# A neural-operator tower on eight cores: the lift's bias row made by a matrix product, and the column transform with its table stationary

## What was changed

Two parts.

- The lift's bias. Before, ScalarE's queue fetches fc_b's first column twice as a row of 128 single words into four partitions of the zeroed tile fc0_n. After, fc_b (3 words a partition) and a new table t_bias (an identity beside a selector of the rows 24, 56, 88, 120) are fetched by ScalarE's queue, VectorE scales the identity by the bias, two matrix products with the selector put the bias rows into PSUM, and VectorE adds them to the weights from there. Ten products of zeros ahead become three, then four.
- The column transform. Before, the data Y are the stationary side (64 columns of it) and the table of 80 columns moves, contracting over all 128 partitions; the table holds the two row halves apart. After, the table (20 columns) is stationary and 256 words of Y move, with a product for each half of 64 partitions and each of four column groups of 32. VectorE then transposes right from PSUM into Xt, without a copy to SBUF. The order of words in Y and of the partitions in the mixing's result changes with it, and the stationary side of the mixing (Xt) is read with a stride of two words.

```diff
-    over_h = np.zeros((2, HW, 4 * KR))
-    h6 = over_h.reshape(2, HW, 2, 2, MODES, 2)
+    over_h = np.zeros((2, HW, 2, 2, MODES))
...
     for i in range(2):
-        h6[i, :, 0, 0, :, i], h6[i, :, 0, 1, :, i] = cos, -sin
-        h6[i, :, 1, 0, :, i], h6[i, :, 1, 1, :, i] = sin, cos
+        over_h[i, :, 0, 0], over_h[i, :, 0, 1] = cos, -sin
+        over_h[i, :, 1, 0], over_h[i, :, 1, 1] = sin, cos
...
-    return {"t_over_w": over_w.reshape(128, J * KR), "t_over_h": over_h.reshape(128, 4 * KR),
+    return {"t_over_w": over_w.reshape(128, J * KR), "t_over_h": over_h.reshape(128, 2 * KR),
...
+            "t_bias": np.concatenate([np.eye(128), np.tile(np.arange(128) % CH == 24, (128, 1))], axis=1)}
...
-        over_w, over_h, back_h, back_w = take(J * KR), take(4 * KR), take(128), take(128)
+        over_w, over_h, back_h, back_w = take(J * KR), take(2 * KR), take(128), take(128)
...
-        F2 = T[0]
...
-        Xt = take(3 * 1280 + 256)
+        XT = take(4096)
+        Xt = [XT[:, 1024 * i:1024 * i + 1024] for i in range(4)] + [T[0][:, 1024 * i:1024 * i + 1024] for i in range(2)]
...
-        idle = Xt[:, 0:512]
+        idle, bias_t, bias_rows = XT[:, 0:512], XT[:, 512:768], XT[:, 768:896]
...
-        Y_RING, F2_RING, S_RING, Z_PAIRS = (4, 5, 6, 7), (0, 1, 2, 3), (4, 5, 6, 7), (4, 6)
+        Y_RING, F2_PAIRS, S_RING, Z_PAIRS = (4, 5, 6, 7), (0, 2), (4, 5, 6, 7), (4, 6)
...
-        WARM_FIRST = 10
+        WARM_FIRST, WARM_SECOND = 3, 4
...
-                p0 = 8 * kk + g
+                p0 = 4 * (g // 2) + 2 * kk + g % 2
...
-            pool.dma_start(biases, t["fc_b"]).then_inc(biases_loaded, 16)
...
             pe.wait_ge(idle_ready, 1)
             for n in range(WARM_FIRST):
+                mm(bank(1), idle[:, 0:128], idle, start=True, stop=True)
+            pe.wait_ge(bias_sb, 1)
+            for i in range(2):
+                m = mm(bank(2)[:, 128 * i:128 * i + 128], bias_t[:, 128:256], bias_rows, start=True, stop=True)
+            m.then_inc(bias_ps, 1)
+            for n in range(WARM_SECOND):
                 mm(bank(1), idle[:, 0:128], idle, start=True, stop=True)
             pe.wait_ge(fc0_negated, 1)
...
-                for n in range(12):
-                    tt, k = divmod(n, 4)
-                    M = 128 if tt < 2 else 64
-                    if tt == 0:
-
-                        pe.wait_ge(y_sb, l * 32 + 24 + 2 * (k + 1))
-                    if l == 0 and n in (2, 4, 6, 8):
-
-                        pe.wait_ge(y_sb, 32)
-                        if n > 2:
-                            pe.wait_ge(x_ready, 2 * (n - 2))
-                        x0(n // 2 - 1)
-                    if l and n == 0:
-                        pe.wait_ge(x_ready, l * 32 + 24)
-                    if n >= 4:
-
-                        pe.wait_ge(f2_sb, l * 12 + n - 3)
-                    for c in range(4):
+                for n in range(6):
+                    tt, k2 = divmod(n, 2)
+                    if n == 0:
+
+                        pe.wait_ge(y_sb, l * 32 + 32)
+                        if l:
+                            pe.wait_ge(x_ready, l * 32 + 24)
+                    if l == 0 and n in (1, 2, 3, 4):
+
+                        if n > 1:
+                            pe.wait_ge(x_ready, 4 * (n - 1))
+                        x0(n - 1)
+                    if n >= 2:
+
+                        pe.wait_ge(xt_sb, l * 6 + n - 1)
+                    for out_ri in range(2):
                         for ri in range(2):
-                            for p in range(0, M, 64):
-                                c0 = ((4 * k + c) * 2 + ri) * MODES * G + tt * 128 + p
-                                m = mm(bank(F2_RING[n % 4])[p:p + 64, 2 * KR * c:2 * KR * c + 2 * KR], Y[:, c0:c0 + 64],
-                                       over_h[:, 2 * KR * ri:2 * KR * ri + 2 * KR], start=ri == 0, stop=ri == 1)
+                            for q in range(4 if tt < 2 else 2):
+                                for e in range(2):
+                                    rows, t0, c0 = slice(64 * e, 64 * e + 64), MODES * (2 * ri + out_ri), (MODES * ri + 8 * tt + 2 * q + k2) * 256
+                                    m = mm(bank(F2_PAIRS[n % 2] + e)[32 * q:32 * q + MODES, 256 * out_ri:256 * out_ri + 256],
+                                           over_h[rows, t0:t0 + MODES], Y[rows, c0:c0 + 256], start=ri == 0, stop=ri == 1)
                     m.then_inc(f2_ps, 1)
 
 
                 for n in range(15):
                     tt, a = divmod(n, 5)
                     P = 128 if tt < 2 else 64
-                    pe.wait_ge(xt_sb, l * 3 + tt + 1)
+                    pe.wait_ge(xt_sb, l * 6 + 2 * tt + 2)
 
                     if n in ACT_SPREADS:
                         pe.wait_ge(a_spread, l * 6 + ACT_SPREADS[n])
@@ -913,8 +917,8 @@
                         pe.wait_ge(s_sb, l * 15 + n - 3)
                     for b in range(4):
                         for k2 in range(2):
-                            c0 = tt * 1280 + (5 * b + a) * 64
-                            lhsT = Xt[0:P, c0 + 32 * k2:c0 + 32 * k2 + 32]
+                            c0 = (5 * b + a) // 2 * 64 + (5 * b + a) % 2
+                            lhsT = Xt[2 * tt + k2][0:P, c0:c0 + 63:2]
                             o = bank(S_RING[n % 4])[32 * b:32 * b + 32, 0:2 * P].rearrange("p (q k o) -> p q k o", k=2, o=CH)
                             c1 = (2 * b + k2) * 128
                             m = mm(o[:, :, k2], lhsT, W[n % 10][0:P, c1:c1 + P], start=True, stop=True)
...
+            act.dma_start(biases, t["fc_b"]).then_inc(biases_loaded, 16)
+            act.dma_start(bias_t, t["t_bias"]).then_inc(biases_loaded, 16)
             act.dma_start(fc0_raw, t["fc0_w"]).then_inc(fc0_loaded, 16)
             act.dma_start(ones, t["t_ones"]).then_inc(ones_loaded, 16)
-            act.wait_ge(fcb_zeroed, 1)
-            for i in range(2):
-                act.dma_start(fc0_n[24:121:32, 128 * i:128 * i + 128],
-                              t["fc_b"][:, 0:1].rearrange("p o -> o p").to_broadcast([4, 128]),
-                              allow_slow_non_contiguous=True).then_inc(fc0_loaded, 16)
             act.wait_ge(ones_loaded, 16)
...
-            act.wait_ge(biases_loaded, 16)
+            act.wait_ge(biases_loaded, 32)
...
-                    dst = Y[:, k * 1280:(k + 1) * 1280].rearrange("p (k i w) -> p k i w", i=2, w=8)
-                    src = bank(Y_RING[n % 4])[:, 0:320].rearrange("p (k i w) -> p k i w", i=2, w=2)
-                    nc.scalar.activation(dst[:, :, :, 2 * u:2 * u + 2], src, ACT.Identity).then_inc(y_sb, 1)
+                    dst = Y.rearrange("p (k c i) -> p c k i", c=CH // 2, i=G)
+                    src = bank(Y_RING[n % 4])[:, 0:320].rearrange("p (c k i) -> p c k i", c=2, i=J)
+                    nc.scalar.activation(dst[:, 2 * k:2 * k + 2, :, 4 * u:4 * u + 4], src, ACT.Identity).then_inc(y_sb, 1)
...
             nc.vector.memset(idle, 0.0).then_inc(idle_ready, 1)
-            nc.vector.memset(fc0_n, 0.0).then_inc(fcb_zeroed, 1)
-            dve.wait_ge(fc0_loaded, 48)
-            nc.vector.tensor_tensor(fc0_w, fc0_raw, fc0_n, ALU.add).then_inc(fc0_summed, 1)
+            dve.wait_ge(biases_loaded, 32)
+            nc.vector.tensor_scalar(bias_rows, bias_t[:, 0:128], fc0_b, None, ALU.mult).then_inc(bias_sb, 1)
+            dve.wait_ge(fc0_loaded, 16)
+            dve.wait_ge(bias_ps, 1)
+            nc.vector.tensor_tensor(fc0_w, fc0_raw, bank(2)[:, 0:256], ALU.add).then_inc(fc0_summed, 1)
             dve.wait_ge(fc0_summed, 1)
             nc.vector.tensor_scalar(fc0_n, fc0_w, -1.0, None, ALU.mult).then_inc(fc0_negated, 1)
...
-                for n in range(12):
-                    tt, k = divmod(n, 4)
-                    M = 128 if tt < 2 else 64
-                    if n == 8:
-                        dve.wait_ge(xt_sb, l * 3 + 1)
-                    dve.wait_ge(f2_ps, l * 12 + n + 1)
-                    c0 = tt % 2 * 1280
-                    dst = F2[0:M, c0:c0 + 1280].rearrange("p (k g c) -> p k g c", g=CH // 2, c=2)
-                    src = bank(F2_RING[n % 4])[0:M, 0:8 * KR].rearrange("p (g k c) -> p k g c", g=4, c=2)
-                    nc.vector.tensor_copy(dst[:, :, 4 * k:4 * k + 4], src).then_inc(f2_sb, 1)
-                    if k == 3:
-                        dve.wait_ge(f2_sb, l * 12 + n + 1)
-                        dst = Xt[0:M, tt * 1280:(tt + 1) * 1280].rearrange("p (x k r i) -> p r x k i",
-                                                                           x=MODES, k=2, r=2)
-                        for ri in range(2):
-                            m = nc.vector.transpose(dst[:, ri], F2[0:M, c0 + 640 * ri:c0 + 640 * ri + 640])
-                        m.then_inc(xt_sb, 1)
-                dve.wait_ge(xt_sb, l * 3 + 3)
+                for n in range(6):
+                    M = 128 if n < 4 else 64
+                    dve.wait_ge(f2_ps, l * 6 + n + 1)
+                    b = F2_PAIRS[n % 2]
```

(16 more changed lines are left out.)

## The program it belongs to

```python
def _spectral_conv(x, w):
    x_ft = jnp.fft.rfft2(x, norm='ortho')
    out = jnp.einsum('bixy,ioxy->boxy', x_ft[:, :, :M1, :M2], w.astype(x_ft.dtype))
    out_ft = jnp.zeros((B, w.shape[1], H, W // 2 + 1), dtype=x_ft.dtype)
    out_ft = out_ft.at[:, :, :M1, :M2].set(out)
    return jnp.fft.irfft2(out_ft, s=(H, W), norm='ortho')
...
x = coords @ fc0_w + fc0_b
x = jnp.transpose(x, (0, 3, 1, 2))
for sw, cw, cb in ((sw0, cw0, cb0), (sw1, cw1, cb1), (sw2, cw2, cb2), (sw3, cw3, cb3)):
    x1 = _spectral_conv(x, sw)
    x2 = jnp.einsum('bchw,oc->bohw', x, cw) + cb[None, :, None, None]
    x = _gelu(x1 + x2)
```

## Baseline

| what | value |
|---|---|
| median of 3 executions | 585.93 us (585.79 to 589.89) |
| the profiled execution's own time | 588.33 us |
| its span on the slowest core (the other cores 578.4 to 583.5) | 586.0 us |
| granted TensorE clock, mean of the span, by core | 0.89 to 0.90 |
| busy: PE, weight loads, VectorE, ScalarE, GpSimd | 499.6, 335.5, 286.8, 222.1, 202.7 us |
| chain that ended last: PE, VectorE, ScalarE, issue, DMA | 61%, 19%, 7%, 7%, 5% |

### One profiled run, no edit

The page is one execution under the profiler, slowest core; times in us unless marked ns, Lnnn a source line. Parts: engine busy times, 40 slices in busy tenths (PEclk is TensorE's granted clock), DMA queues, the critical chain, the costliest instruction groups (busy, mean ns, idle before and its releaser), DMA issues.

```text
span 586.0 us, 21636 instructions; the slowest of 8 cores (578.4 to 586.0 us)
## 1 busy us (share of the span) xinstructions
PE 499.6 (85%) x10093; PEld 335.5 (57%) x10093; DVE 286.8 (49%) x417; ACT 222.1 (38%) x326; POOL 202.7 (35%) x117
## 2 busy tenths in 40 slices
PE   7399996889889799989978988997998799688993
PEld 3378882456789445569935557993464311134572
DVE  0365376536557553755754373575431000485547
ACT  2034542224670013457001435800135658643522
POOL 1600520638845154974506396450000000341011
PEclk9599999699999859999975998997599979997977
DMA  5010013110001221000131100003400000000000
GB/s 120 26 53 2 3 26 116 48 43 4 8 3 26 86 74 48 3 9 3 26 101 59 48 3 8 3 26 97 153 4 3 2 1 1 1 0 0 1 0 19
DMA packets 8817, 18.46 MB, mean 31 GB/s; under 512 B 2392, under 2 KB 4568, under 8 KB 8600
## 3 DMA queue, kind: packets, MB, share of 16 engines
q1 hardware_dynamic: 6960, 16.12, 9.2%
q10 hardware_dynamic: 1704, 0.96, 0.8%
q0 software_dynamic: 64, 0.00, 0.0%
HBM read 10.26 MB, written 0.26 MB: 18 GB/s over the span
## 4 chain that ended last, share of the span: by engine, by line
PE 61%; DVE 19%; ACT 7%; issue 7%; DMA 5%; SPq 0%; ACTq 0%; DVEq 0%
PE ps L963 11%; PE ps L949 11%; PE ps L894 9%; PE ps L868 9%; PE ps L936 6%; ACT arena L1072 5%; DVE modes L1165 4%; DMA modes<-fc_b 3%; DVE modes L1155 3%; PE ps L823 3%; DVE arena L1097 2%; DMA arena<-modes 2%; DVE arena L1112 2%; PE ps L832 2%; ACT arena L1065 2%
## 5 line engine op out<-in xcount | busy, mean ns | idle before, releaser
L277 POOL TENSOR_TENSOR arena<-arena 128x1024 f32<-128x1024 f32 (+1 forms) x52 | 83.4, 1636 | 165.0 <-DMA arena<-sw 88.3
L1072 ACT ACTIVATE arena<-ps,arena 128x1024 f32<-128x1024 f32 x64 | 69.1, 1113 | 180.2 <-PE ps L963 180.2
L262 POOL TENSOR_TENSOR modes<-arena 128x1024 f32<-128x1024 f32 x42 | 99.4, 2413 | 45.6 <-ACT arena L1072 34.6
L868 PE MATMUL ps<-arena 128*64 128x80 f32 x2048 | 74.9, 236 | 3.1 <-DVE arena L1112 2.5
L1040 ACT ACTIVATE modes<-ps 128x320 f32<-128x320 f32 x128 | 61.5, 482 | 41.2 <-PE ps L868 33.5
L868 PEld LDWEIGHTS ps<-arena 128*64 128x64 f32 x2048 | 73.3, 140 | 4.9 <-DVE arena L1112 3.0
L949 PE MATMUL ps<-arena 64*64 64x512 f32 x512 | 71.8, 665 | 4.4 <-ACT arena L1028 1.6
L1165 DVE STREAM_TRANSPOSE arena<-ps 128x1024 f32<-128x1024 f32 x32 | 38.1, 1229 | 62.7 <-PE ps L936 62.7
L1112 DVE STREAM_TRANSPOSE arena<-modes 128x1024 f32<-128x1024 f32 x48 | 55.8, 1214 | 14.4 <-POOL modes L262 6.5
L936 PE MATMUL ps<-arena 40*128 40x320 f32 x160 | 47.1, 730 | 12.7 <-DMA arena<-modes 8.4
L963 PEld LDWEIGHTS ps<-arena,modes 64*64 64x64 f32 x2048 | 39.2, 156 | 30.0 <-issue 12.3
(11 more groups left out here) (141 smaller groups left out, 547.6 us busy)
## 6 DMA issues: line engine op xcount, KB each, us to landing
arena<-sw SPq DMA_DIRECT2D x8, 640.0 KB, 5.7
arena<-modes SPq DMA_DIRECT2D x24, 100.0 KB
modes<-modes SPq DMA_DIRECT2D x24, 100.0 KB
arena<-tail_w SPq DMA_DIRECT2D x1, 1804.5 KB, 10.6
arena<-sw SPq DMA_DIRECT2D x4, 320.0 KB, 4.0
modes<-x SPq DMA_DIRECT2D x4, 256.0 KB
arena<-modes SPq DMA_DIRECT2D x16, 50.0 KB
arena<-modes ACTq DMA_DIRECT2D x8, 100.0 KB
```

The lines of the kernel that those rows point to most:

```text
L262: ops.tensor_tensor(halves[e % 6].rearrange("p (h w) -> p h w", w=32), src[:, 0], src[:, 1], ALU.subtract if odd else ALU.add).then_inc(do ...
L277: nc.gpsimd.tensor_tensor(dst, src.to_broadcast([128, 8, Q, CH]), own.to_broadcast([128, 8, Q, CH]), ALU.mult).then_inc(w_spread, 1)
L868: m = mm(o[p:p + 64, :, odd], T[u % 2][:, c0 + p // 64:c0 + 128:2], over_w[:, 80 * odd:80 * odd + 80], start=True, stop=True)
L1072: nc.scalar.activation(dst, src, ACT.Gelu, bias=cb).then_inc(x_ready, 2)
```

## On the chip

| | before | after |
|---|---|---|
| median | 587.01 us (4 executions, 585.79 to 589.89) | 566.89 us (4 executions, 564.66 to 568.78) |
| spans of the 8 cores, profiled execution | 578.4 to 586.0 us | 556.0 to 566.6 us |
| mean granted clock, by core | 0.89 to 0.90 | 0.89 to 0.91 |

A forecast was written before the change was run, and what follows sets the result against it. It took the start, waiting for one transfer, and each layer's column transform, limited by the matrix engine, as what matters: 586 - 8 - 9 is 569, with 2 us kept aside 571 us; range 560 to 584 eight times in ten.

The forecast's parts named there:

- the start: Before the first fold: dropping the single-word bias transfer lets the fold start near 16 us instead of 24, 8 us less.
- the column transform: Column transform of each layer: 13.29 us falls to 10.6; net 2.2 us a layer, 9 us in all.
- 2 us were kept aside: Whole kernel: 2 us added to the 569 us sum for a colder clock and layer 0's extra waits.
- The new inputs: Start: with 128 KB tables queued behind each other, the new inputs take 10 to 11 us.
- What follows them: Start, behind the new inputs: scaling, two small products, addition and negation take some 5 us.
- The 66 ns for each product: Column transform: 256-column products in eight tiles take 66 ns each, from 75 ns at L823; 42 us in all.
- The strongest way to the other side: Column transform: 64 by 32 tiles run only four at a time, 77 us instead of 54.7; about 604 us; slower given 0.11.
- The later start of the transform: Column transform: it starts only when the last row-stage copy is in, about 0.9 us later.
- the shorter end: End of the column transform in each layer: its closing vector work is 0.5 us shorter.
- The transposes: Column transform: a pair of new transposes costs about 1.25 us, below a burst's 2.1 us, so they stay hidden.
- net 2.2 us a layer, 9 in all: All four layers: 2.7 us less transform, 0.9 us later start, 0.5 us shorter end; net 2.2 us each, 9 in all.

## Looking back

### Why the prediction was right

The forecast was 571 us (560 to 584), the measured time is 566.9. The direction and the range held. Of the two main terms the first, the start, was too small by half (8 us, measured 16) and the second, the column transform, too large by 4 us (9 us, measured 5); 2 us were kept aside. Forecast 8 + 9 - 2 = 15 us, measured about 16 + 5 = 20. That two misses of opposite sign brought the sum within 5 us is luck.

**The main cause.** The kernel is faster because nothing at the start waits for the bias in single words any more. With only the bias's half of the change (the new table, its two matrix products, fewer products of zeros) the kernel took 571.4 us beside 587.2, 15.8 us of the 20. With the bias fetched as a ready table of whole rows, without any matrix product, it took 571.4 us beside 585.8: so it is the form of the transfer that cost the time, single words into four partitions instead of whole rows into 128. In the kernel before, ScalarE's queue was busy for 8.64 us with issuing the two transfers of 512 words each, and they had landed only at 20.46 us. In the kernel after, the table for the bias was there at 6.2 us and the lift's weights at 9.0. The Trainium skill, page "DMA: Bandwidth & Descriptors", section "Rules for kernel authors", says that a strided last dimension is lowered to one descriptor per element; the trace agrees, as the packets of ScalarE's queue fell from 1704 to 960 although two tables of 128 rows came to it; in the first 25 us, on core 0, those of 4 bytes fell from 1192 to 192.

**The start was forecast at 8 us and brought 15 to 16.** The mechanism was right and the size off, in three places.

- The new inputs were put at 10 to 11 us; the weights were in at 9.0, and the image's first part was ready at 10.5. About 1.5 us.
- What follows them was put at some 5 us, with 1.53 and 1.88 us for the addition and the negation. They took 0.42 and 0.29, and with the rest the folds started at 11.0 instead of 16. These are the same operations on the same sizes. In order of time, the kernel before, from 19.5 us:

```profile
19.84 7.67 POOL L277 TENSOR_TENSOR arena<-arena 128x1024 f32<-128x1024 f32 x4 [17.22 <-DMA arena<-sw]
20.48 1.52 DVE L1085 TENSOR_TENSOR fc_parts<-modes 128x256 f32<-128x256 f32 x1 [18.80 <-DMA modes<-fc_b]
22.04 1.87 DVE L1087 TENSOR_SCALAR modes<-fc_parts 128x256 f32<-128x256 f32 x1
```

  and the kernel after, from 8.5 us:

```profile
8.96 0.42 DVE L1088 TENSOR_TENSOR fc_parts<-modes,ps 128x256 f32<-128x256 f32 x1 [2.48 <-DMA modes<-fc_w]
...
9.41 0.29 DVE L1090 TENSOR_SCALAR modes<-fc_parts 128x256 f32<-128x256 f32 x1
```

  Before, GpSimd ran its weight products of 1.9 us each over them; after, VectorE is done before GpSimd's weights have landed. With the bias as whole rows, VectorE's addition reads SBUF twice as before, and took 0.42 us too, so it isn't the operand in PSUM. The Trainium skill, page "SBUF — State Buffer", section "SBUF: two separate sides", calls the port pair of the two engines an exclusive lock, held for a whole instruction; the trace agrees, since each of the two operations took longer by about one GpSimd product at most (1.1 and 1.6 us). A late small operation costs more than an early one.
- From the first fold to the first row transform it took 11.4 us instead of 13.3, where the forecast kept 2 us aside for a colder clock and layer 0's waits. Before, on core 0, the matrix engine had done its ten products of zeros by 12.7 us and then waited 11.3 us for the bias; the granted clock was at the lower level, 1.2 GHz, from 14.5 to 17 us on, for 13.7 us on seven of eight cores, over the folds. After, it has no such gap and the clock is at the upper level, 2.4 GHz, up to 70 us at least. That is 1.9 us, with the opposite sign. With twenty products of zeros instead of ten in the kernel before, one core kept the upper level through the folds and took 11.39 us too, while the seven whose clock fell took 12.6 to 13.7.

**The column transform itself was forecast at 10.6 us a layer and took 10.48 in layers 1 to 3.** The 66 ns for each product had been taken from products in eight tiles of another shape, with a guess for longer bursts. That it came out is luck in part: a product took 54 ns in the full bursts and 108 ns in the last two, and 66 is near the mean. The trace gives the real account. These are the starts of the matmul instructions in layer 1, core 1, kernel after:

```
163.34 163.34 163.35 163.36 163.37 163.38 163.38 163.39 | 163.57 163.57 163.58 ... | 163.78 163.79 ... | 164.00 164.01 ...
```

Eight start together, every 0.216 us. The four full bursts of a layer have 128 products, which are 256 instructions, in 32 slots of eight; the last two bursts have only two of the four column groups, 64 instructions in 16 slots of four. 48 slots of 0.216 us make 10.4 us. Before, two start together every 0.069 us (256 instructions, 128 slots), and the last 64 one by one: 192 slots make 13.3 us. The Trainium skill, page "TensorEngine Tiling (Array Packing)", section "Available Configurations", lists 64 by 32 as a form with eight tiles; the trace agrees, with eight starts in a slot. The strongest way to the other side, four tiles at a time and 604 us, did not come.

**The small terms of layers 1 to 3 held.** The later start of the transform was put at 0.9 us and was 0.7 to 0.9; the shorter end was put at 0.5 us, and the stretch from the mixing to the back transform became 0.5 to 1.0 us shorter. The transposes took 696 ns, 1.4 us a pair and not 1.25; a burst took 1.7 us and not 2.1, so they stayed below it. Layers 1 to 3 together: 3 x 2.9 less for the transform, 2.3 more ahead of it, 2.1 less behind it: 8.4 us gained. Straight from the traces, from layer 1's row transform to the end, it is less: the kernel with only the column's half of the change took 421.3 us there, 7.9 less than before, and the kernel after 420.6, 6.1 less than the one with only the bias's half.

**The step that failed is "net 2.2 us a layer, 9 in all": layer 0 gave 3.6 to 4.7 us back.** The forecast took layer 0 as a layer like the others, with at most part of the 2 us kept aside for its waits. With the column part alone the kernel took 582.3 us beside 587.2, 4.9 us less and not 8.4 and more. From layer 0's mixing to layer 1's row transform the column part makes the time 76.0 us instead of 72.4, and beside the bias part 78.0 instead of 73.3. Three things happen there.

- A new wait. The last four of GpSimd's weight products in a layer need a transfer that is asked for only when the weight copies before it are done, ScalarE's among them, which in layer 0 come behind its copies of the lift. In order of time, kernel after, SyncE's queue and GpSimd:

```profile
64.30 0.53 SPq L749 DMA_DIRECT2D arena<-sw  x1
...
68.61 4.03 POOL L277 TENSOR_TENSOR arena<-arena 128x512 f32<-128x512 f32 x4 [13.79 <-DMA arena<-sw]
```

  and the matrix engine's last products of the mixing (in brackets its idle time before them):

```profile
69.75 0.46 PE L924 MATMUL ps<-arena 64*32 64x64 f32 x16 [0.90 <-issue]
70.75 0.69 PE L924 MATMUL ps<-arena 64*32 64x64 f32 x32 [0.54 <-issue]
71.75 0.45 PE L924 MATMUL ps<-arena 64*32 64x64 f32 x16 [0.31 <-issue]
72.74 0.67 PE L924 MATMUL ps<-arena 64*32 64x64 f32 x16 [0.55 <-issue]
73.34 6.52 PE L813 MATMUL ps<-modes,fc_parts 32*128 32x512 f32 x32
```

  They start 1.00 us apart, the pace of GpSimd's products (4.03 us for four), and not at their own. In the kernel with the bias part alone GpSimd has the same work at 69.2 us, but the mixing starts 1.1 us later (65.2 instead of 64.1, medians), and the gaps there are smaller:

```profile
72.35 0.72 PE L926 MATMUL ps<-arena 64*32 64x64 f32 x16 [0.29 <-issue]
73.35 0.45 PE L926 MATMUL ps<-arena 64*32 64x64 f32 x16 [0.27 <-issue]
```

  So most of what the faster transform saves in layer 0 is waited away before the mixing's end: the transform gets 1.9 us shorter but starts 0.7 later, and the stretch from the mixing to the back transform gets 1.2 to 2.5 us longer.
- A second wait, in the back transform over the width, some 40 to 45 us behind the mixing's start. The matrix engine stands still before the last few of a group of 128 products, and no semaphore that the profile shows ended the wait. On seven cores of the kernel after it is 2.3 to 4.2 us long, on the eighth 1.4; in the kernel before it is at most 2.2 us, with the bias part alone at most 1.6. The kernel after, core 1, and the kernel with the bias part alone, core 4:

```profile
108.93 0.33 PE L967 MATMUL ps<-arena,modes 64*64 64x64 f32 x2 [2.96 <-issue]
```

```profile
106.99 0.34 PE L969 MATMUL ps<-arena,modes 64*64 64x64 f32 x4 [1.38 <-issue]
```

  In the trace of the DMA packets this wait ends 1.3 to 1.6 us after a packet of 16 KB of the queue that the page lists as "instruction" had ended, on every core that has it, in all four kernels (before, after and each half alone). So it looks like a wait for the program's own instructions; no run tests that, nor what makes it longer here.
- The clock. Right at the first gaps, at 71 to 74 us, the clock fell to its lower level for 3.4 to 6.8 us on five of eight cores; the 32 products of the lift (L813, the last row shown with the first wait) took 6.52 us. With the bias part alone one core has so early a stretch, at 78.5 us. On six of the seven cores with the long second wait a further stretch of 3.4 to 6.9 us began in that wait or within 2 us of its end. With the old transform in layer 0 alone the clock's low time between 60 and 165 us was 17.1 us instead of 23.9, the second wait was at most 1.4 us, and the stage from the mixing to layer 1 took 72.0 us instead of 78.0.

That low clock goes with this time is seen between the cores of one run, that of the column part alone: 77.8 to 78.2 us on the four cores with 24 to 27 us at the lower level, 72.2 to 74.1 on the four with 10 to 17. The four slow ones are also those with the longer second wait, 2.2 to 3.0 us beside 1.2 to 1.7, so the two are not separated. The early stretch at the first gaps is not what decides: two cores of that run have it and took 74.1 and 72.9 us, and two cores of the kernel after have none and took 79.7 and 77.1. That the waits bring the low clock on is argued from where it begins; no run took them away and left the transform. So the step is known, and that it is layer 0 with the new transform is shown; how the loss divides between waits and clock stays open. Nor did the undone layer 0 make the kernel measurably faster, 564.1 us, ratio 0.9653 beside 0.9649: its slowest core in the trace had 27 us of low clock all the same, and the slowest core is the time.

### What to carry to other kernels

Look at what the first compute instruction waits for, and at how that transfer is cut: here 4 KB in single words landed 12.5 us later than 128 KB in whole rows, and the small operations behind it then met another engine's work and a lower clock, so that the gain of mending it was more than the transfer's own delay. For small matmuls count slots and not products: how many tiles start together, how long a slot is, and how many of the last ones run half empty. A faster stage is worth its difference only where the next one's other inputs are early too: check in every layer, the first one above all, which input of the next stage lands last.

### What the runs showed of the hardware that was not expected

- The same VectorE operation of 128 x 256 took 0.29 us alone and 1.87 us while GpSimd worked (the negation), the addition 0.42 and 1.52 us.
- Twenty instead of ten products of zeros at the start kept the clock high until 24 us, and then it fell in the folds on seven of eight cores; the kernel took 588.5 us beside 587.2.
- The matrix engine stood still for up to 4.2 us inside a group of 128 products, and went on 1.3 to 1.6 us after a 16 KB packet of the instruction queue had ended.
- With two row halves one after the other, their products overlapped at the seam: 37 matmul instructions in 0.9 us, after 16.
